# Signals of TensorE made by a drain behind the instruction instead of an increment on it, in a DLRM tower on one core

## What was changed

In each place where a matmul or a transpose of TensorE incremented a semaphore, the increment is taken off it, and a `drain` of TensorE is put behind it that increments the same semaphore by the same amount. The waits, the order of the work and the other engines are as before. The eleven hot steps have eight such signals each; the other signals are one for the transposed ids, 16 for the broadcasts of ids, one for each group (24), gram unit (8) and pairs step (2), four for each tile's first layer, two for its second and one for its last.

```diff
@@ the hot step: eight times in each of eleven
                         nc.tensor.matmul(bank, tab_lo[0:RP, n, c], one_hot,
-                                         start=False, stop=c == R8 - 1).then_inc(hot_used, 1)
+                                         start=False, stop=c == R8 - 1)
+                        nc.tensor.drain().then_inc(hot_used, 1)
@@ broadcasts of ids
-                nc.tensor.matmul(ps[:, IDV[h] + n % 2, 0:HB], picks, cols, start=True, stop=True).then_inc(ids_bc_dve, 1)
+                nc.tensor.matmul(ps[:, IDV[h] + n % 2, 0:HB], picks, cols, start=True, stop=True)
+                nc.tensor.drain().then_inc(ids_bc_dve, 1)
...
@@ group of transposes
-                        last = nc.tensor.transpose(ps[:, ROT + bank_of(s), m * P:(m + 1) * P], src, ident[:])
-                    last.then_inc(group_ps, 1)
+                        nc.tensor.transpose(ps[:, ROT + bank_of(s), m * P:(m + 1) * P], src, ident[:])
+                    nc.tensor.drain().then_inc(group_ps, 1)
@@ gram unit, behind its 64 matmuls
-                    last.then_inc(gram_ps, 1)
+                    nc.tensor.drain().then_inc(gram_ps, 1)
@@ pairs
-                    nc.tensor.transpose(ps[0:NPD, ROT + bank_of(s), 0:P], dots[:, t % 2], ident[:]).then_inc(dots_ps, 1)
+                    nc.tensor.transpose(ps[0:NPD, ROT + bank_of(s), 0:P], dots[:, t % 2], ident[:])
+                    nc.tensor.drain().then_inc(dots_ps, 1)
@@ first layer, a block of 128 outputs
-                    last.then_inc(l1_ps, 1)
+                    nc.tensor.drain().then_inc(l1_ps, 1)
@@ second layer, a half
-                        last.then_inc(l2_ps, 1)
+                        nc.tensor.drain().then_inc(l2_ps, 1)
@@ last layer
-                    nc.tensor.matmul(Y_PS, w_3[:, 1:2].to_broadcast([P, P]), h2_t[:, 1], start=False, stop=True).then_inc(y_ps, 1)
+                    nc.tensor.matmul(Y_PS, w_3[:, 1:2].to_broadcast([P, P]), h2_t[:, 1], start=False, stop=True)
+                    nc.tensor.drain().then_inc(y_ps, 1)
```

More of the change, by code:

```diff
@@ L616, in _ @@
             for t in range(T):
-                last = nc.tensor.transpose(ps[0:NF - 1, IDV[1], t * P:(t + 1) * P], ids_f[:, t], ident[:])
-            last.then_inc(ids_t_ps, 1)
+                nc.tensor.transpose(ps[0:NF - 1, IDV[1], t * P:(t + 1) * P], ids_f[:, t], ident[:])
+            nc.tensor.drain().then_inc(ids_t_ps, 1)
             def broadcast_ids(h, n):
@@ L629, in broadcast_ids @@
                 cols = ids_t[:, h * HB:(h + 1) * HB]
-                nc.tensor.matmul(ps[:, IDV[h] + n % 2, 0:HB], picks, cols, start=True, stop=True).then_inc(ids_bc_dve, 1)
+                nc.tensor.matmul(ps[:, IDV[h] + n % 2, 0:HB], picks, cols, start=True, stop=True)
+                nc.tensor.drain().then_inc(ids_bc_dve, 1)
                 if h == 0:
-                    nc.tensor.matmul(ps[:, IDA + n % 2, 0:HB], picks, cols, start=True, stop=True).then_inc(ids_bc_act, 1)
+                    nc.tensor.matmul(ps[:, IDA + n % 2, 0:HB], picks, cols, start=True, stop=True)
+                    nc.tensor.drain().then_inc(ids_bc_act, 1)
             def wait_bank(s):
@@ L697, in _ @@
                             b0 = u * UB + g * GB + q
-                            last = nc.tensor.matmul(ps[32 * q:32 * (q + GT), bank, col:col + GC],
+                            nc.tensor.matmul(ps[32 * q:32 * (q + GT), bank, col:col + GC],
                                                     emb_t[:, t, b0:b0 + GT, :].rearrange("p b f -> p (b f)"),
                                                     emb_t[:, t, b0:b0 + GT, 0:NCOL], start=True, stop=True)
-                    last.then_inc(gram_ps, 1)
+                    nc.tensor.drain().then_inc(gram_ps, 1)
                 elif s[0] == "pairs":
@@ L735, in _ @@
                             wait_stored(pe, ("pairs", t))
-                        last = nc.tensor.matmul(block_ps(c), weights[:, k, cols], z[:, t % 2, k, :],
+                        nc.tensor.matmul(block_ps(c), weights[:, k, cols], z[:, t % 2, k, :],
                                                 start=False, stop=k == nk - 1)
-                    last.then_inc(l1_ps, 1)
+                    nc.tensor.drain().then_inc(l1_ps, 1)
                 elif s[0] == "end":
@@ L747, in _ @@
                                 pe.wait_ge(h1_ready, t * NB + max(c + 1, NB - 1))
-                            last = nc.tensor.matmul(h2_ps(m), w_2[:, c, m * P:(m + 1) * P], h1_t[:, t % 2, c],
+                            nc.tensor.matmul(h2_ps(m), w_2[:, c, m * P:(m + 1) * P], h1_t[:, t % 2, c],
                                                     start=c == 0, stop=c == NB - 1)
-                        last.then_inc(l2_ps, 1)
+                        nc.tensor.drain().then_inc(l2_ps, 1)
                 elif s[0] == "y":
```

## The computation

```python
e = jnp.stack([tbl_0[ids[:, 0]], ..., tbl_25[ids[:, 25]]], axis=1)          # 512 x 26 x 128
combined = jnp.concatenate([dense_features[:, None, :], e], axis=1)        # 512 x 27 x 128
interactions = jnp.einsum('bfd,bgd->bfg', combined, combined)
z = jnp.concatenate([dense_features, interactions[:, iu, ju]], axis=1)     # pairs above the diagonal
h = jnp.concatenate([z, r_dense_features], axis=1)                         # 512 x 607
h = jnp.maximum(h @ W_top1 + b_top1, 0.0)                                  # 607 x 512
h = jnp.maximum(h @ W_top2 + b_top2, 0.0)                                  # 512 x 256
y = h @ W_top3                                                             # 256 x 1
```

## Where the time went without the edit

| | |
|---|---|
| time, median of 3 | 218.14 us (218.05 to 220.02) |
| the profiled execution: time, span | 213.23 us, 211.3 us |
| mean granted TensorE clock | 0.758 of full speed |
| TensorE matmuls busy | 113.7 us (54%), x1052 |
| TensorE weight loads busy | 100.7 us (48%), x1052 |
| VectorE, ScalarE, GpSimd busy | 74.6, 72.4, 79.5 us |
| chain that ended last | PE 41%; issue 27%; another core or an unknown queue 16%; ACT 6%; DVE 6%; DMA 3% |

### Profiler output for the unedited kernel

The page is one execution under the profiler, slowest core; times in us unless marked ns, Lnnn a source line. Parts: engine busy times, 40 slices in busy tenths (PEclk is TensorE's granted clock), DMA queues, the critical chain, the costliest instruction groups (busy, mean ns, idle before and its releaser), DMA issues.

```text
span 211.3 us, 2762 instructions
## 1 busy us (share of the span) xinstructions
PE 113.7 (54%) x1052; PEld 100.7 (48%) x1052; DVE 74.6 (35%) x181; ACT 72.4 (34%) x179; POOL 79.5 (38%) x89
## 2 busy tenths in 40 slices
PE   1695061020006967211668943212699997798695
PEld 0484060010006746111557742111599897797595
DVE  3794000051006770000446900002430977970800
ACT  6784015000006400005598400002464327443821
POOL 2777777777700077775000077775000000000000
PEclk9999558555555995555589995555589999799999
DMA  7558942129300011121000011211000000000000
GB/s 182 125 164 236 271 123 74 54 57 302 116 15 5 2 37 50 53 61 50 0 0 4 7 37 50 60 52 50 3 2 6 3 0 3 0 3 3 3 0 0
DMA packets 6291, 11.96 MB, mean 57 GB/s; under 512 B 2683, under 2 KB 3295, under 8 KB 6150
## 3 DMA queue, kind: packets, MB, share of 16 engines
q1 hardware_dynamic: 3509, 6.15, 10.0%
q0 software_dynamic: 2624, 5.38, 9.4%
q10 hardware_dynamic: 144, 0.26, 0.5%
HBM read 10.65 MB, written 0.00 MB: 50 GB/s over the span
## 4 chain that ended last, share of the span: by engine, by line
PE 41%; issue 27%; another core or an unknown queue 16%; ACT 6%; DVE 6%; DMA 3%; SPq 0%; DVEq 0%; ACTq 0%
PE ps L698 12%; PE ps L736 8%; PE ps L660 4%; PE ps L677 4%; PE ps L663 4%; PE ps L748 3%; PE ps L643 3%; ACT z L490 3%; DVE hot L548 2%; DVE z L582 2%; DMA ids_i<-in_ids_dram 2%; DMA tab<-in_tbl_dram 1%; PE ps L630 1%; ACT tab_hi L430 1%
## 5 line engine op out<-in xcount | busy, mean ns | idle before, releaser
L415 POOL DMA_INDIRECT rows<-in_tbl_dram,ids_i x82 | 78.7, 960 | 66.3 <-PE ps L677 39.1
L698 PE MATMUL ps<-emb_t 128*64 128x52 f32 x512 | 27.0, 242 | 37.4 <-issue 34.9
L660 PE MATMUL ps<-hot,tab_hi 125*128 125x256 f32 x88 | 30.6, 366 | 28.9 <-ACT emb_t L460 18.8
L548 DVE TENSOR_SCALAR hot<-ps,row_no 125x256 fp32r<-125x256 f32 x73 | 29.8, 474 | 45.3 <-remote 41.7
L490 ACT COPY z<-ps 32x80 f32<-32x80 f32 (+2 forms) x80 | 25.5, 319 | 58.1 <-remote 47.4
L698 PEld LDWEIGHTS ps<-emb_t 128*64 128x64 f32 x512 | 22.6, 156 | 43.1 <-issue 40.9
L660 PEld LDWEIGHTS ps<-hot,tab_hi 125*128 125x128 f32 x88 | 22.9, 260 | 30.3 <-ACT emb_t L460 19.2
L663 PE MATMUL ps<-hot,tab_lo 125*128 125x256 f32 x88 | 29.3, 352 | 1.3 <-DVE tab_lo L536 0.9
L582 DVE COPY z<-ps 32x80 f32<-32x80 f32 (+2 forms) x42 | 13.0, 310 | 33.5 <-remote 24.8
L663 PEld LDWEIGHTS ps<-hot,tab_lo 125*128 125x128 f32 x88 | 22.7, 258 | 2.5 <-issue 1.3
L677 PE MATMUL ps<-ident,rows 128*128 128x128 f32 x82 | 14.8, 302 | 16.3 <-DVE emb_t L569 12.9
(11 more groups left out here) (48 smaller groups left out, 92.5 us busy)
## 6 DMA issues: line engine op xcount, KB each, us to landing
tab<-in_tbl_dram SPq DMA_DIRECT2D x6, 448.0 KB
rows<-in_tbl_dram,ids_i POOLq DMA_INDIRECT x82
w_fold<-w_pair SPq DMA_DIRECT2D x1, 1024.0 KB
w<-in_W_top_dram SPq DMA_DIRECT2D x1, 512.0 KB
tab<-in_tbl_dram SPq DMA_DIRECT2D x6, 52.0 KB
x_rows<-in_r_dense_features_dram ACTq DMA_DIRECT2D x1, 256.0 KB, 3.3
w_x<-in_W_top_dram SPq DMA_DIRECT2D x1, 256.0 KB
h_t<-in_W_top_dram SPq DMA_DIRECT2D x1, 256.0 KB
```

Source lines behind the costliest of these rows:

```text
L415: pool.indirect_dma_start(out=rows[:, t % 2, gathered.index(f), :], out_offset=None, in_=tables[f - 1], in_offset=bass.IndirectOffsetOnAxi ...
L548: nc.vector.tensor_scalar(hot[0:RP, k % OHB], ps[0:RP, IDV[h] + n % 2, 0:HB], row_no[0:RP, c:c + 1], None, ALU.is_equal).then_inc(hot_dve, 1)
L660: nc.tensor.matmul(bank, tab_hi[0:RP, n, c], one_hot, start=c == 0, stop=False)
L698: last = nc.tensor.matmul(ps[32 * q:32 * (q + GT), bank, col:col + GC], emb_t[:, t, b0:b0 + GT, :].rearrange("p b f -> p (b f)"), emb_t[:, ...
```

## A guess before measuring

Outside GpSimd's gathers TensorE was taken to bound the kernel; 97 path drains at 0.22 us add 21 us to 218, so 239 us, with 8 in 10 between 229 and 253 us.

## Measured

The kernel now needs 26.8% more time.

| | before | after |
|---|---|---|
| time, median of 10 | 218.20 us (212.96 to 220.02) | 275.75 us (270.16 to 278.92) |
| ratio | | 1.268, 95% interval 1.251 to 1.285 |
| profiled execution: time, span | 213.23, 211.3 us | 273.14, 271.2 us |
| start of one hot-step pair (two matmuls) to the next, full / low clock | 0.24 / 0.43 us | 0.575 / 0.875 us |

Some executions of either kernel take 1.5% or more longer than its fastest; the ratio compares the faster ones alone, and the two medians give 1.264.

A forecast was written before the change was run, and what follows sets the result against it.

The forecast's parts named there:

- an increment on a matmul costs TensorE nothing: Hot-step matmul pairs before the change: the second carries an increment and no gap follows, so it is free now.
- a drain stops the stream: TensorE's matmul stream: a drain waits until the matmul ahead has ended, costing at least the overlap, 0.16 or 0.20 us.
- a drain costs 0.22 us: Each drain on the path: 0.22 us taken as likely, over 97 drains 21 us.
- The overlapped tail: Matmul ahead of a drain: lost overlap of at least 0.16 us at full clock, 0.20 us at the low clock.
- the start from idle at 0.24 us: Weight load behind a drain, if it waits too: another 0.24 us, from four matmuls at 1.12 against 0.88 us.
- its bad case of 0.40 us a drain: Each path drain exposes tail and weight load both, 0.16 + 0.24 us, giving 218 + 39 = 257 us.
- the clock would be as before: TensorE's clock: a clock staying low for the gaps appeared only as an alternative giving 257 us.
- the way to 257 us: Whole kernel: drains exposing tail and weight load both, or a clock that stays low for the gaps; 218 + 39 us.
- 97 drains lie on the path: Of 167 drains, about 12 between 64 and 79 us, 32 between 112 and 122 us, 53 after 150 us.
- The count of 53 behind the last gathers: After 150 us, where the layers stream without a gap: 53 drains on the path at 0.22 us each.
- drains within the gathers are free: GpSimd's gather stretches: drains inside them cost nothing; the gathers just start later.
- The rival: Signals to ScalarE and VectorE: said to arrive slightly later with drains, adding little; no separate chance given.

## Review

### Why the prediction was wrong

The kernel went from 218.2 to 275.75 us (1.268 times the time by the faster runs). The prediction said 239 us, 229 to 253: the direction was right, and so was what a drain does to the stream; the price of one, the clock and the drains that count were not, and the size was short by 37 us.

**That an increment on a matmul costs TensorE nothing, and a drain stops the stream: right.** With increments on the instructions and silent drains behind them the kernel took 282.7 us, so it is the drain; with a second drain ahead of each, another 12 us only, so most of it is the break in the stream and not the instruction's own passage. A drain instruction gives up the overlap of matmuls. The Trainium skill ("TensorE: Matmul & The Clock Gate", "Part 2: What happens when you issue a matmul") says that the drain of one matmul runs under the fill of the next and that this is why a stream's spacing is shorter than a matmul; the trace agrees, with 0.28 us for a matmul and 0.12 us from start to start.

**That a drain costs 0.22 us: this is the term that was mis-sized.** It measured 0.34 us at the full clock (a hot-step pair of matmuls 0.575 us for 0.24) and 0.45 at the low one (0.875 for 0.43). The overlapped tail, 0.16 to 0.20 us, was taken as nearly the whole. The rest is the start from idle, 0.10 us at the full clock and 0.16 at the low one, and the drain's own passage, 0.07 to 0.08 us, which its price left out. Both are paid every time: the next weight load waits too. In a stream it began 0.12 us (low clock 0.21) ahead of its matmul, which is while the matmul before ran; behind a drain it begins 0.08 us after that matmul has ended, and together with its own.

The prediction had priced the start from idle at 0.24 us, but only in its bad case of 0.40 us a drain. That price was misread. It compared four matmuls of a stream with four behind an idle stretch in the view of the chain, 0.88 and 1.12 us. There the 0.88 us count only from the end of the matmul ahead (155.84 us), so the 0.16 us of overlap are in the 0.24 already, and 0.16 + 0.24 has them twice. TensorE's timeline of the kernel before has the starts:

```profile
155.68 1.04 PE L643 MATMUL ps<-emb_t,w_x 128*128 128x128 f32 x4
156.54 1.96 PE L736 MATMUL ps<-z,w_fold 128*128 128x128 f32 x16
...
165.29 1.12 PE L643 MATMUL ps<-emb_t,w_x 128*128 128x128 f32 x4 [0.47 <-ACT y L517]
166.24 1.96 PE L736 MATMUL ps<-z,w_fold 128*128 128x128 f32 x16
```

From start to the next start it is 0.86 us in the stream and 0.95 behind the idle stretch: 0.09 us for a start from idle, as the 0.10 measured. That 0.40 us lies between the measured 0.34 and 0.45 is luck.

In the layers at the full clock a drain cost about the same as in the hot steps: from tile 1's first-layer start to its next gram unit took 7.95 us before (165.29 to 173.24) and 11.08 after (216.07 to 227.15), with eight drains: 0.39 us each.

**That the clock would be as before: wrong.** It was named only as the way to 257 us. Before, the hot steps from 106 to 120 us ran at the full clock almost from the start; after, only the first four pairs behind the gathers did, and from 131 us until the next gathers (164 us) the granted clock was 0.50. Windows of the changed kernel:

```profile
64.00:75.00 11.00, 9.50 (x26) 5.82 (x25) 3.19 (x6) 3.43 (x9) 0.00 (x0) 1.00 0.01 2
148.00:153.00 5.00, 4.51 (x12) 2.80 (x11) 0.00 (x0) 0.39 (x1) 0.00 (x0) 0.50 0.00 0
216.00:227.00 11.00, 9.66 (x62) 8.06 (x62) 7.13 (x17) 2.46 (x8) 0.00 (x0) 1.00 0.01 1
```

(stretch, length, busy us of PE, PEld, DVE, ACT, POOL with their numbers of instructions, granted clock, DMA share, GB/s.) The granted clock of 0.50 is 1.2 of 2.4 GHz. 28 pairs from 131 to 162 us at 0.875 for 0.575 us are 8.4 us, and a hot step at 77 us, whose counterpart before ran at the full clock, 2.4 more. Without drains five of the seven hot steps outside the gathers from 64 us on ran at the full clock (pairs 0.24 us apart), and four of seven with one drain a step; with eight drains a step, and no others, it was one of eight. No run held the drains and changed the clock alone, so this share is worked out from rows and not isolated.

**That 97 drains lie on the path: too few.** At 0.22 us each it had 2.6 us of drains ahead of tile 2's gathers, 7.0 between these and tile 3's, and 11.7 behind; measured were 14.1, 28.3 and 17.5 us. The count of 53 behind the last gathers fits (0.33 us each), the other two don't. From 64 us to tile 2's gathers it counted one hot step and left the other to run beside VectorE's building; VectorE needs 3.2 us for a step, TensorE with drains 7.0, so both steps counted. Behind tile 2's gathers it counted three hot steps and took the fourth as covered by a wait of 2.8 us; each step there now takes 9.1 us with its group and broadcast (before 2.9), and five steps lie on the path, one of them out of the gathers: 51.9 us for 23.6.

**That drains within the gathers are free: wrong.** One drain behind a gram unit held TensorE for 23.2 us until tile 2's gathers had ended, and a hot step of 7 us and 17 more gram matmuls came behind them. With the 11 signals inside the two later stretches back as increments, TensorE went on there, and in the profile the time from tile 2's to tile 3's gathers was 7.9 us shorter. Over the whole kernel little of it arrived (270.05 us, 1.261 of before, for 1.268, a difference within the noise), since a slower clock in the last hot step and a later start of the gathers took 4 us of that profile.

**The main cause** is the 88 drains of the hot steps, one behind every second matmul. Those alone gave 257.3 us, 43 more than the 214.6 of before in that session and three quarters of the whole slowdown; with one drain a step, 11 in all and no others, the kernel took 217.35 us, 1.3% over before. The 79 other drains alone gave 238.0 us.

The rival, that signals made by a drain come late and hold up the other engines, is out: with the signals on the matmuls and silent drains behind them the kernel was no faster (282.7 us), and freeing the one-hot buffers eight at a time, later still, cost 3 us over before (217.35 for 214.45).

### What to carry to other kernels

Put the increment on the last matmul or transpose; a drain behind it is priced as tail, restart and its own passage (here 0.16 + 0.10 + 0.08 = 0.34 us at the full clock and 0.20 + 0.16 + 0.08, about 0.45, at the low one, against matmuls 0.12 to 0.21 us apart). Take such terms from start to start in the timeline, not from the chain, whose pieces are cut where the one before ends. Then ask what the thinner stream does to the clock. Where a drain is needed, its number is what matters: one for eight matmul pairs gave back 40 of 43 us. Work that hides beside something slow is hidden only while TensorE may run past its own signals: ask what an instruction that waits for completion would hold back there.

### What the runs showed of the hardware

- While GpSimd issues its gathers (one in 1.25 us), a drain of TensorE can take microseconds: 4.1 to 5.6 us for each hot-step pair from 35 to 63 us, 23.2 us behind the first gram unit, 21.8 us behind the first hot-step pair in the kernel with hot-step drains alone (its stretch from 95.5 to 118.1 us). In the kernel before, the copies that wait for that first gram unit started 18.5 us after its last matmul (97.21 for 78.69 us), so the signal or its reader is slow there without drains too; TensorE did not wait for it, though it got only 17 gram matmuls in from 85.5 to 102.4 us. The reason is open: no run tried it.
- Two drains in a row cost 0.07 us more than one at either clock (pairs 0.95 for 0.875 us, 0.65 for 0.575).
- The granted clock of the changed kernel's first 90 us can't be right: the window from 64 to 75 us shows 1.00 and that from 148 to 153 us 0.50, yet pairs take 0.875 us in both. So its mean of 0.811, higher than the 0.758 before, says nothing; the spacing of equal matmuls does. The Trainium skill ("TensorE: Matmul & The Clock Gate", "Seeing it yourself") warns that the clock events of a trace have been unreliable, and the trace agrees with it, by the two pairs of 0.875 us.
